# Routing fourteen of sixteen strips by expert, with places given strip by strip and rows scattered to the output

### Which function is being tuned?

```python
def _L0_gnn_ref(H, A_tilde, W):
    d_inv_sqrt = jnp.sum(A_tilde, axis=1) ** (-0.5)
    A_norm = d_inv_sqrt[:, None] * A_tilde * d_inv_sqrt[None, :]
    return jax.nn.relu(A_norm @ H @ W)

def _L0_ffn_ref(x, router_w, router_b, W1, b1, W2, b2):   # E = 32, D = 128, H = 32
    logits = xf @ router_w.T + router_b
    idx = jnp.argmax(logits, axis=-1)
    h = jax.nn.relu(jnp.einsum('nd,ndh->nh', xf, jnp.take(W1, idx, axis=0)) + jnp.take(b1, idx, axis=0))
    return jax.nn.relu(jnp.einsum('nh,nhd->nd', h, jnp.take(W2, idx, axis=0)) + jnp.take(b2, idx, axis=0))

x = x + _L0_gnn_ref(_layernorm(x), adj, W)      # x: (8192, 128)
x = x + _L0_ffn_ref(_layernorm(x), ...)
```

### Which lines change?

Fourteen strips are routed instead of twelve, in 22 groups of four tiles, and two go densely through all experts. A strip's places are worked out as soon as it is ranked: VectorE keeps, for each expert, the rows seen, the rows that its opened tiles hold and the place of its last tile, and opens tiles as a strip needs them. Rank products go to a bank of their own (`rt`). Four products per strip (`mark`, by one column) add up in a row of a bank which expert each tile belongs to; they stand four steps behind the rank. A row of `sorted_rows` holds the normalized row, the row itself and its number in the output, 257 words; a ring of three strips of such rows is scattered strip by strip. All of `sorted_rows` is filled ahead with a row whose number lies outside the output, in the last five strips of the first phase. A group's result is added to its rows right away and scattered to the output by number, four indirect transfers per group; rows with a number outside are skipped. The single placing step, the gather back, the adds and the twelve stores are gone. Groups stand one to a step. Tiles come in a ring of five, results in a ring of seven.

```diff
-    NR = 12
...
+    WIDE = 2 * D + 1
+    NOWHERE = 1 << 20
...
         step(at + 7, "rank", n)
-    step(at + 7, "place")
-    PLACED = at + 7
-    at += 15
+        step(at + (11 if n < NR - 1 else 10), "mark", n)
+    PLACED = at + 10
+    FIRST_GROUP = PLACED + 11
     for n in range(NR, STRIPS - 2):
-        at = max(ready[n], at)
+        at = max(ready[n], PLACED + 1)
         step(at, "message", n)
         step(at + 4, "flip", n)
         step(at + 5, "route", n)
...
         for c in range(QUARTERS):
             step(at + 8, "experts", n, c)
         step(at + 9, "emit", n)
-        at += 9
-    FIRST_GROUP = at + 1
+        FIRST_GROUP = max(FIRST_GROUP, at + 10)
     for k in range(GROUPS + 2):
-        step(min(end - 1, FIRST_GROUP + k // 2), "group", k)
+        step(min(end - 1, FIRST_GROUP + k), "group", k)
     m, n = STRIPS - 2, STRIPS - 1
-    at = max(ready[m], FIRST_GROUP + GROUPS // 2 + 1)
+    at = max(ready[m], FIRST_GROUP) + 1
     assert at + 7 < end
     step(at, "message", m)
     step(at + 4, "flip", m)
...
+        steps_at[end] += [("experts", n, c)]
+    steps_at[end] += [("emit", n)]
     TAIL = end + 1
...
+        def row_of(n):
+            return row[n % ROW_RING]
         hid_r = [room(TG * P) for _ in range(2)]
...
-        TILE_RING, RES_RING = 4, 4
-        y_tile, res, y_tile_t = y_all[0:TILE_RING], y_all[TILE_RING:TILE_RING + RES_RING], y_all[8:10]
...
             def load_first_tiles():
-                sp.wait_ge(rows_sorted, 16 * BLOCKS)
+                for i in range(ROW_RING):
+                    sp.wait_ge(rows_sorted[i], 16 * B * len(range(i, NR, ROW_RING)))
                 for k in range(TILE_RING):
-                    sp.dma_start(y_tile[k].rearrange("p (k f) -> p k f", k=TG), y_rows_v[k]).then_inc(tile_in[k], 16)
...
+            pool.memset(no_row[:, 0:2 * D], 0.0).then_inc(sort_set, 1)
+            pool.memset(no_row[:, 2 * D:WIDE].bitcast(I32), NOWHERE).then_inc(sort_set, 1)
+            pool.wait_ge(sort_set, 2)
+            FILL_FROM, FILL = 11, 5
...
                 for u in range(2):
                     add_quarters(s, u)
+                if s >= FILL_FROM:
+                    for k in range(FILL * (s - FILL_FROM), min(GROUPS, FILL * (s - FILL_FROM + 1))):
+                        pool.dma_start(sorted_v[k], no_row[:, :].unsqueeze(1).broadcast_to((P, TG, WIDE)))\
+                            .then_inc(zeroed, 16)
+            assert FILL * (STRIPS - FILL_FROM) >= GROUPS
             load_x(STRIPS, ffn[0])
             pool.wait_ge(piece_used, N1)
...
+                pool.iota(row_of(n)[:, :, 2 * D:WIDE].bitcast(I32), pattern=[[1, B], [1, 1]], base=ROWS * ffn[n],
+                          channel_multiplier=B).then_inc(f_numbered, 1)
+                pool.wait_ge(f_numbered, n + 1)
+                pool.wait_ge(f_placed, n + 1)
+                for b in range(B):
+                    j = B * n + b
+                    pool.indirect_dma_start(out=sorted_rows,
+                                            out_offset=bass.IndirectOffsetOnAxis(ap=pos[:, j:j + 1], axis=0),
+                                            in_=row_of(n)[:, b, :], in_offset=None)\
+                        .then_inc(rows_sorted[n % ROW_RING], 16)
             for n in range(NR, STRIPS - 2):
-                store(n)
+                load_x(STRIPS + n + 2, ffn[n + 2])
             for k in range(GROUPS):
                 pool.wait_ge(r_res, k + 1)
-                pool.dma_start(z_rows_v[k], res[k % RES_RING].rearrange("p (k f) -> p k f", k=TG))\
-                    .then_inc(res_out[k % RES_RING], 16)
+                for j in range(TG):
+                    pool.indirect_dma_start(out=out, in_offset=None, in_=res[k % RES_RING][:, D * j:D * j + D],
+                                            out_offset=bass.IndirectOffsetOnAxis(
+                                                ap=out_row[:, TG * k + j:TG * k + j + 1], axis=0),
+                                            bounds_check=N - 1, oob_is_err=False).then_inc(res_out[k % RES_RING], 16)
             for i in range(RES_RING):
-                pool.wait_ge(res_out[i], 16 * len(range(i, GROUPS, RES_RING)))
-            for j in range(BLOCKS):
...
-                    act.wait_ge(r_turned, k + 1)
-                    act.dma_start(y_tile[k % TILE_RING].rearrange("p (k f) -> p k f", k=TG), y_rows_v[k + TILE_RING])\
-                        .then_inc(tile_in[k % TILE_RING], 16)
+                if TILE_RING <= k + 2 < GROUPS:
+                    act.wait_ge(r_res, k + 2 - TILE_RING + 1)
+                    act.dma_start(tile[(k + 2) % TILE_RING], sorted_v[k + 2]).then_inc(tile_in[(k + 2) % TILE_RING], 16)
             def experts(n, quarter):
...
             def rank(n):
+                def wide(v):
+                    return v.unsqueeze(1).broadcast_to((P, B, E))
+                in_strip = rt[:, 0:B * E].rearrange("p (b e) -> p b e", b=B)
+                before, now = run[n % 2], run[(n + 1) % 2]
                 dve.wait_ge(f_rank_made, n + 1)
...
+                if n > 0:
+                    dve.wait_ge(f_tiles_counted, n)
+                chain(nc.vector.tensor_tensor(now, before, rt[:, B * E:B * E + E], ALU.add))
+                chain(nc.vector.tensor_tensor(over, now, held, ALU.subtract))
+                chain(nc.vector.tensor_tensor(wants, over.unsqueeze(2).broadcast_to((P, E, TG)),
+                                              steps.unsqueeze(1).broadcast_to((P, E, TG)), ALU.is_gt))
+                chain(nc.vector.tensor_reduce(more, wants, AX.X, ALU.add))
+                chain(nc.vector.tensor_tensor_scan(upto[n % 2], one, more, 0.0 if n == 0 else upto[(n + 1) % 2][:, E - 1:E],
+                                                   ALU.mult, ALU.add))
+                chain(nc.vector.tensor_tensor(base, upto[n % 2], more, ALU.subtract))
+                chain(nc.vector.tensor_tensor(gap, held, before, ALU.subtract))
+                chain(nc.vector.scalar_tensor_tensor(jump, base, float(P), behind, ALU.mult, ALU.subtract))
+                chain(nc.vector.tensor_tensor(start, behind, gap, ALU.subtract))
+                chain(nc.vector.tensor_tensor(late, in_strip, wide(gap), ALU.is_ge))
+                chain(nc.vector.tensor_tensor(late, late, wide(jump), ALU.mult))
+                ins = nc.vector.tensor_tensor(ranks, in_strip, wide(start), ALU.add)
+                ins.then_inc(f_ranked, 1)
+                dve.wait_ge(f_ranked, n + 1)
+                chain(nc.vector.tensor_tensor(ranks, ranks, late, ALU.add))
+                chain(nc.vector.tensor_tensor(ranks, ranks, onehot_r[n % 2], ALU.mult))
+                chain(nc.vector.tensor_reduce(rank_row, ranks, AX.X, ALU.add))
+                nc.vector.tensor_copy(pos[:, B * n:B * n + B], rank_row).then_inc(f_placed, 1)
+                nc.vector.tensor_scalar(expert_no, first[:, :], float(E), None, ALU.add)
+                nc.vector.tensor_tensor(opens_tile, rank_row.unsqueeze(2).broadcast_to((P, B, GROUPS * TG)),
+                                        tile_row.unsqueeze(1).broadcast_to((P, B, GROUPS * TG)), ALU.is_equal)\
+                    .then_inc(f_marked, 1)
+                chain(nc.vector.scalar_tensor_tensor(held, more, float(P), held, ALU.mult, ALU.add))
+                chain(nc.vector.scalar_tensor_tensor(change, upto[n % 2], float(P), behind, ALU.mult, ALU.subtract))
+                chain(nc.vector.scalar_tensor_tensor(change, more, 0.0, change, ALU.is_gt, ALU.mult))
+                chain(nc.vector.tensor_tensor(behind, behind, change, ALU.add))
+            def mark(n):
+                if n == 0:
+                    for k in range(2):
+                        nc.vector.memset(hid_r[k][HID:HID + 1, :], 1.0)
+                if n == NR - 1:
+                    dve.wait_ge(f_tiles_counted, NR)
+                    nc.vector.tensor_copy(tile_expert[0:1, :], rz[0:1, 0:GROUPS * TG]).then_inc(f_tile_experts, 1)
...
                     if k >= RES_RING:
-                        dve.wait_ge(res_out[k % RES_RING], 16 * (k // RES_RING))
-                    nc.vector.tensor_copy(res[k % RES_RING], ro[:, :]).then_inc(r_res, 1)
...
-                                               ALU.max, ALU.add).then_inc(f_added, 1)
+                        dve.wait_ge(res_out[k % RES_RING], 16 * TG * (k // RES_RING))
+                    nc.vector.tensor_copy(out_row[:, TG * k:TG * k + TG],
+                                          tile[k % TILE_RING][:, :, 2 * D:WIDE].bitcast(U32).rearrange("p k o -> p (k o)"))
+                    nc.vector.scalar_tensor_tensor(res[k % RES_RING].rearrange("p (k f) -> p k f", k=TG),
+                                                   ro[:, :].rearrange("p (k f) -> p k f", k=TG), 0.0,
+                                                   tile[k % TILE_RING][:, :, D:2 * D], ALU.max, ALU.add)\
...
...
             def rank(n):
                 pe.wait_ge(f_onehot, n + 1)
-                hot = onehot_all[:, n, :, :]
```

(163 more changed lines are left out.)

32 lines of the change are left out of this document (4 added, 28 removed).

### What did one profiled run look like?

The page is one execution under the profiler, slowest core; times in us unless marked ns, Lnnn a source line. Parts: engine busy times, 40 slices in busy tenths (PEclk is TensorE's granted clock), DMA queues, the critical chain, the costliest instruction groups (busy, mean ns, idle before and its releaser), DMA issues.

```text
span 1218.8 us, 14627 instructions
## 1 busy us (share of the span) xinstructions
PE 1081.0 (89%) x4726; PEld 810.8 (67%) x4726; DVE 712.6 (58%) x1164; ACT 688.4 (56%) x2220; POOL 172.3 (14%) x270
## 2 busy tenths in 40 slices
PE   0226587999999999999999999999999979999996
PEld 0115476788888888888888888655555535577555
DVE  4576767777778686675866665344433463333325
ACT  6787879888979787787876666111111102232122
POOL 1000000000000000000000000421000057412474
PEclk9966778999999999999999999999999989999999
DMA  9999999999999898897978774699888849679834
GB/s 377 429 429 427 426 407 418 394 421 392 412 419 361 348 380 339 300 350 285 357 293 337 270 307 174 225 357 343 308 276 279 271 139 341 203 229 282 302 93 152
DMA packets 74092, 391.49 MB, mean 321 GB/s; under 512 B 9288, under 2 KB 29984, under 8 KB 57632
## 3 DMA queue, kind: packets, MB, share of 16 engines
q1 hardware_dynamic: 55680, 358.94, 76.9%
q0 software_dynamic: 9536, 27.32, 6.5%
q10 hardware_dynamic: 8800, 4.30, 1.2%
HBM read 372.70 MB, written 17.83 MB: 320 GB/s over the span
## 4 chain that ended last, share of the span: by engine, by line
PE 70%; DMA 14%; ACT 11%; DVE 3%; issue 2%; SPq 0%; POOL 0%; DVEq 0%; ACTq 0%
PE bank L894 37%; PE bank L909 20%; DMA raw<-in_adj 13%; ACT discard L581 10%; PE bank L1043 2%; PE bank L1027 2%; PE bank L1012 2%; PE bank L1001 2%; PE bank L942 1%; PE bank L956 1%; DMA turned<-in_adj_t 1%; PE bank L991 1%; PE bank L950 1%; ACT root L568 1%; PE bank L917 0%
## 5 line engine op out<-in xcount | busy, mean ns | idle before, releaser
L581 ACT ACTIVATE discard<-raw 128x512 bf16<-128x512 f32 x920 | 564.7, 616 | 37.6 <-DMA raw<-in_adj 36.3
L894 PE MATMUL bank<-turned,g 128*128 128x256 f32 x2120 | 491.2, 388 | 8.0 <-DVE turned L701 7.3
L894 PEld LDWEIGHTS bank<-turned,g 128*128 128x128 f32 x2120 | 410.5, 195 | 67.1 <-DVE turned L701 8.9
L701 DVE STREAM_TRANSPOSE turned<-raw 128x1024 f32<-128x1024 f32 x265 | 308.0, 1211 | 42.8 <-DMA raw<-in_adj 39.6
L909 PE MATMUL bank<-turned,g 128*128 128x512 f32 x608 | 280.6, 604 | 8.7 <-DMA turned<-in_adj_t 7.9
L909 PEld LDWEIGHTS bank<-turned,g 128*128 128x128 f32 x608 | 110.5, 192 | 122.9 <-issue 111.9
L581 ACT ACTIVATION_READ_ACCUMULATOR discard<-raw 128x1 f32 x920 | 172.4, 187 | 0.0
L894 PE MATMUL bank<-prod,g 128*128 128x256 f32 x464 | 113.2, 388 | 3.1 <-DVE prod L701 3.1
L463 POOL TENSOR_TENSOR pairs<-part 128x16 f32<-128x16 f32 x32 | 6.7, 211 | 675.1 <-ACT discard L581 675.1
L894 PEld LDWEIGHTS bank<-prod,g 128*128 128x128 f32 x464 | 89.6, 195 | 17.4 <-DVE prod L701 4.7
L728 DVE TENSOR_REDUCE part<-raw 128x3 f32<-128x1536 f32 (+2 forms) x42 | 61.7, 1469 | 48.9 <-DMA raw<-in_adj 48.9
(11 more groups left out here) (123 smaller groups left out, 730.1 us busy)
## 6 DMA issues: line engine op xcount, KB each, us to landing
raw<-in_adj SPq DMA_DIRECT2D x128, 2048.0 KB, 9.8
turned<-in_adj_t SPq DMA_DIRECT2D x152, 512.0 KB, 5.1
xs<-in_x POOLq DMA_DIRECT2D x32, 256.0 KB, 5.8
raw<-in_pack SPq DMA_DIRECT2D x80, 80.5 KB, 3.1
y_rows<-raw POOLq DMA_DIRECT2D x20, 256.0 KB, 7.2
z_rows<-raw POOLq DMA_DIRECT2D x20, 256.0 KB, 5.3
raw<-y_rows ACTq DMA_DIRECT2D x16, 256.0 KB, 4.1
out<-prod SPq DMA_DIRECT2D x12, 256.0 KB, 2.8
```

The lines of the kernel that those rows point to most:

```text
L581: nc.scalar.activation(discard[:, k % 2, :], raw[:, n % RAW, i, :], ACT.Copy, accum_out=part[:, s % 2, u, i, q:q + 1])\
L701: nc.vector.transpose(dst, src[:, :, :, p[2] % TQ, :]).then_inc(piece_turned, 1)
L894: ins = nc.tensor.matmul(bank[:, HROWS * u:HROWS * u + HROWS], g[:, t, b, :], slot(p)[:, b, :], start=(b == groups[0] and i in opens), sto ...
```

### What were the times without the change?

| | before |
|---|---|
| median of 3 runs | 1219.14 us (1217.31 to 1222.16) |
| profiled execution, its own time / its span | 1220.72 us / 1218.8 us |
| TensorE busy | 1081.0 us, 89% of the span |
| VectorE busy | 712.6 us, 58% |
| ScalarE busy | 688.4 us, 56% |
| GpSimd busy | 172.3 us, 14% |
| mean granted TensorE clock | 0.962 |
| DMA | 391.49 MB, mean 321 GB/s |
| chain that ended last | TensorE 70%, DMA 14%, ScalarE 11%, VectorE 3% |

### What was predicted before the run?

TensorE was taken as the limit from mid-program: net about -15 us in its stream, -7 us of wait and -2 us at the end gave 1195 us; 5 us added made 1200 us, range 1184 to 1222.

### Faster or slower?

Faster: a run takes 1.6% less time than it did.

The kernel after takes 1200.46 us (median of 4 runs, 1200.28 to 1200.76) against 1219.6 us before (median of 4 runs, 1217.31 to 1222.16). The ratio is 0.984, 95% interval 0.9822 to 0.9859: 1.6% faster. The profiled execution's span went from 1218.8 to 1198.6 us, 20.2 us less.

The account below looks back on a forecast made before the run.

Parts of the forecast that it names:

- Dense work out: TensorE: two strips no longer go through all experts, eight slices of 1.75 us each, 28.0 us saved.
- Two more groups: TensorE: two added groups at 2.6 us each cost 5.2 us.
- Marks (the small products that note each tile's expert) and more ranks: TensorE: 56 small products at 0.11 us each add 6 us, two more ranks about 2 us.
- The wait taken away: TensorE's long wait for adjacency pieces, put on SyncE's queue behind the placing step, goes: -7 us, of 7.9 us waited.
- The end: End of the kernel: the last adds (1.20 us) and the twelve stores behind them go, -2 us.
- The allowance of 5 us: Added for busier DMA engines where groups run and VectorE's longer rank ahead of the next strip's normalization: 5 us.
- The slow case: Group steps moving 1.6 MB take 5.4 us against 4.5; the fill delays x loads; together about 35 us, 1228 us.

### Why the total was right, and which terms were not

The forecast was 1200 us from a sum of terms in TensorE's stream; the kernel took 1200.46 us. Several terms erred, and they nearly cancelled: a wait that was 9 us worse than forecast was made up by 5 us of allowance that was not needed, by 3.3 us more saved at the end and by smaller ones. The direction and the main cause were foreseen; that the total came within 1 us is luck.

**The main cause.** Two of four strips leave the dense path, and the new order makes room for two more routed ones. With the new order but twelve strips routed the kernel took 0.9987 of the time before (0.9969 to 1.0004); with fourteen it takes 0.984. The old order with fourteen took 1.0542: GpSimd's 56 scatters, 1.3 us from start to start, stood in one block of 72 us behind the placing step, TensorE waited 52.4 us for its first tile, and 56 gathers outlasted the dense end by 25 us. So neither half gains alone: from 0.9987 to 0.984, about 18 us, is what two more routed strips bring within the new order. The order is what lets the strips pay, the strips are what is gained.

**Dense work out, predicted -28 us: right, a little small.** The sum took only the eight slices of 1.75 us each. In the trace before, a whole dense block between two pieces runs from 1014.24 to 1029.18 us, 14.94 us with the expert number and bias products; two are 29.9 us, and 0.2 us each of the choice beside. TensorE's timeline before, the block's first product and the piece behind it:

```profile
1014.24 0.39 PE L1052 MATMUL bank<-turned 32*128 32x512 bf16 x1
...
1029.18 1.02 PE L909 MATMUL bank<-turned,g 128*128 128x512 f32 x2
```

**Two more groups, +5.2 us: right, and short of one thing.** The three batches of a group are 0.44 + 0.99 + 1.08 = 2.51 us. But a piece between two groups takes 1.91 us, one in an unbroken row 1.72 us (eleven took 19.09 us, the first of them 1.91 us), and with one group to a step the groups break 19 pieces out of the row, not 11: about 1.5 us more, an estimate from those two lines.

**Marks (the small products that note each tile's expert) and more ranks, +8 us: about right in sum.** The four marks of a strip take 0.25 us on the chain, where the forecast had 0.44 us; it had no term for the break in the row. A strip's period of eight steps went from 16.29 us (794.31 - 778.02) to 16.74 us (811.38 - 794.64), 0.45 us for marks and the break in the row; twelve strips make 5.4 us, and two more routed strips about 1 us. VectorE's rank grew from 1.2 us to 5.7 us (962.38 to 968.09) and pushed the next normalization back, but TensorE's waits for it stayed at 1.3 us, once.

**The wait taken away, predicted -7 us: this step failed.** It held that the long wait for adjacency pieces stood behind the placing step, and that little would be left in its place. The first half was right. In the kernel before, SyncE's queue breaks off at 974 us and goes on with the tiles' weights only at 992.76 us; VectorE wrote the experts from 990.80 us on, and TensorE then waited 6.74 us for a piece. SyncE's timeline before:

```profile
931.14 42.84 SPq L396 DMA_DIRECT2D turned<-in_adj_t  x22
992.76 1.92 SPq L407 DMA_DIRECT2D raw<-in_pack  x4
```

VectorE's timeline before, the placing step's last operation:

```profile
990.80 0.19 DVE L814 TENSOR_SCALAR turned<-turned 1x80 int32<-1x80 f32 x1
```

TensorE's timeline before, the wait and the products on either side of it:

```profile
988.42 3.60 PE L909 MATMUL bank<-turned,g 128*128 128x512 f32 x8
998.76 5.40 PE L909 MATMUL bank<-turned,g 128*128 128x512 f32 x8 [6.74 <-DMA turned<-in_adj_t]
```

The second half was wrong, because the forecast didn't ask what stands ahead of the first tiles in SyncE's queue. SyncE's timeline after:

```profile
1038.12 1.90 SPq L421 DMA_DIRECT2D raw<-in_pack  x4
1040.06 0.90 SPq L410 DMA_DIRECT2D turned<-in_adj_t  x2
1042.50 1.90 SPq L421 DMA_DIRECT2D raw<-in_pack  x4
1044.44 0.90 SPq L410 DMA_DIRECT2D turned<-in_adj_t  x2
1047.22 2.37 SPq L421 DMA_DIRECT2D raw<-in_pack  x4
...
1050.66 5.20 SPq L428 DMA_DIRECT2D prod<-sorted_rows  x5
```

GpSimd's last scatter after, and TensorE's first group:

```profile
1034.78 0.96 POOL L542 DMA_INDIRECT sorted_rows<-raw,turned  x1 [0.31 <-issue]
```

```profile
1057.31 1.12 PE L1020 MATMUL bank<-ident,prod 128*128 128x128 f32 x4 [7.03 <-DMA prod<-sorted_rows]
```

Four weight loads and two pieces take 1042.50 - 1038.12 = 4.4 us of that queue, and TensorE eats two pieces in 3.5 us. SyncE falls behind, and the tile loads behind the weights start at 1050.66 us, when TensorE has just reached the first group, although GpSimd had issued the last scatter at 1034.78 us. (Where ScalarE waits for the rows and starts these loads, it starts them 4.2 us after the last scatter, 1040.23 against 1036.00 us; so the rows lay ready here at about 1039 us, an estimate.) TensorE waits 7.03 us and runs the next products at half speed. With nothing changed but that ScalarE starts these five loads, as soon as the rows have landed, the kernel took 0.9768 of the time before, not 0.984. So the change took 7.9 us of wait away and put 9.9 us back, and most of what came back was a matter of the queue's order.

**The end, predicted -2 us: too small.** From the last result of a dense strip to the span's end it was 1218.8 - 1210.92 = 7.9 us before (the last adds and stores) and is 1198.6 - 1196.06 = 2.5 us after (one store): -5.3 us. The forecast counted the adds and hardly the stores behind them.

**The allowance of 5 us for the transfers and for VectorE's longer rank.** VectorE's rank cost no wait. Apart from the first tile, tiles were waited for 2.9 us in all (9.9 - 7.0), although the DMA share was 0.98 from 1080 to 1120 us. The slow case, in which the groups run at the pace of the transfers and the fill holds up the first phase, did not come. It counted 1.6 MB for each group's step; from the first group to the last, 1057.3 to 1157 us, 27.00 MB moved, 1.2 MB for each of 22 groups. Of the 22 tiles, 88 weight loads and 19 pieces that the groups and the steps between them use only 17, 72 and 13 were issued in that time; the others had been issued before. (Its sum is also off by a little: 35 us on 1195 us make 1230 us, not 1228 us.) The x loads did land late behind the fill, later than it had said (below), but TensorE had work enough in hand.

Summed as measured: -30.3 (dense work), +5.0 (groups), +1.5 (broken rows), +6.4 (marks and ranks), +2.0 (waits), -5.3 (the end) make -20.7 us, against -20.2 us in the spans. The half clock behind the long wait stands on both sides and is left out: before, eight products behind the 6.74 us took 5.40 us where 3.60 us was usual, 1.8 us more; after, it is 2.05 us (1.12 for 0.44 us and 3.28 for 1.91 us).

### What carries over to other kernels?

When work moves off the engine that bounds a kernel, ask which other engine has to serialize something first: here 56 scatters at 1.3 us each on GpSimd cost TensorE nothing while they ran strip by strip beside it, and 52 us of wait in one block. When a wait is taken away, read the queue that ended it and look at what its next needed transfer stands behind; a queue that issues in order turns early data into a late load. A sum can come out right with wrong terms, so compare each term with the trace, above all when the total agrees.

### What was not expected of the hardware?

A transfer can take seven times as long with nothing lost. In the last strips of the first phase the x loads share GpSimd's queue with the fill. Two answers on the x tile from 440 to 720 us, four loads in each, first the kernel before:

```profile
DMA to landing us min/median/max: 3.5/3.5/3.5
```

and the kernel after:

```profile
DMA to landing us min/median/max: 6.1/24.9/30.4
```

The x loads took 24.9 us at the median instead of 3.5 us, and TensorE stayed busy 80.00 of 80.00 us from 640 to 720 us.

A wait on TensorE costs more than its length. Behind the 7.03 us of idle time the four products of a piece took 3.28 us on the chain, not 1.91 us, and the granted clock was 0.56 from 1057.30 to 1062.00 us and 1.00 from there to 1066.00 us. The Trainium skill, "TensorE: Matmul & The Clock Gate", section "What's actually happening", names half and full rate as the only two states, with idle time as the way to the lower; the trace agrees. Taking the wait away brought about 8.8 us (5 to 12 us by the intervals), although 2.7 us of wait for a later tile came instead: the waits for tiles fell by 6.3 us, and the 2.05 us lost behind the wait went with them.
